# A fused FFN, state-space and FFN block on eight cores: loads of the first and last stage reordered, four z groups of each chunk moved into the scan

### What is the reference?

```python
x = x + 0.5 * layernorm(x) @ sign(Wf).T          # FFN 1
u = layernorm(x)                                 # attention part
xc = silu(causal_conv4(u @ Wx.T));  z = silu(u @ Wz.T)
b, c = xc @ Wb.T, xc @ Wc.T;  dt = softplus(xc @ Wdt.T + b_dt)
# scan over time: state = exp(dt*a) * state + dt*b (x) xc;  y = c . state
y = scan(xc, b, c, dt) + d_param * xc
y = groupnorm(y) * z          # mean and variance over the whole sequence, per head
x = x + y @ Wout.T
x = x + 0.5 * layernorm(x) @ sign(Wf).T          # FFN 2, same weight
```

### What does the change do?

The first x, the weights and the first three ring blocks are now issued from GpSimd's queue ahead of its constants, the ring blocks straight from the float32 weights, and the cast copy of Wb and Wc is issued with the load of the second chunk's x, which moves behind the sixth x group. From the second chunk on the last four z groups are issued inside the scan, one a subchunk. In the last chunk Wout is loaded in four parts, y and z of the first output chunk get loads of their own, its gates go into the tail, and its eight o groups into the last scan, two a subchunk.

```diff
-def scan_steps(m):
+def scan_steps(m, fill):
+
+
     out = []
     for su in range(NSUB):
         out += [("Bt", m, su), ("G", m, su, 0), ("G", m, su, 1)]
+        out += fill[su][0]
         out += [("D", m, su, 0), ("D", m, su, 1)]
         out += [("Y", m, su, j) for j in range(4)]
+        out += fill[su][1]
         if su + 2 < NSUB:
             out.append(("xt", m, su + 2))
     return out
 
 
 def main_steps(m):
+
+    held = KI - NFILL if m > 0 else KI
     groups = [("x", m, ot) for ot in range(LEAD)]
     for ot in range(LEAD, KI):
-        groups += [("z", m, ot - LEAD), ("x", m, ot)]
-    groups += [("z", m, ot) for ot in range(KI - LEAD, KI)]
-    scan = scan_steps(m - 1) if m > 0 else []
+        if ot - LEAD < held:
+            groups.append(("z", m, ot - LEAD))
+        groups.append(("x", m, ot))
+    groups += [("z", m, ot) for ot in range(KI - LEAD, held)]
...
-        if kind == "x" and ot in (4, 7, 10, 13) and m + 1 < NM:
-            out.append(("L1", m + 1, (ot - 4) // 3))
+        if kind == "x" and m == 0 and ot == 5:
+            out.append(("x0", 1))
+        if kind == "x" and m + 1 < NM:
+            when = (9, 11, 13, 15) if m == 0 else (4, 7, 10, 13)
+            if ot in when:
+                out.append(("L1", m + 1, when.index(ot)))
         if kind == "x" and ot in (4, 10) and m > 0:
             out.append(("xt", m - 1, ot // 10))
-        if kind == "z" and ot == KI - LEAD:
-            out += [("silu", m, KI - 1), ("xcst", m, 3)]
         if kind == "z" and ot % 2 == 1:
             out.append(("zst", m, ot // 2))
-    return out + scan
+        if m == NM - 1 and kind == "x" and ot in (9, 13):
+            out.append(("wout", (ot - 9) // 4))
+        if m == NM - 1 and kind == "x" and ot == 11:
+            out.append(("yl", 0))
+    last = [("silu", m, KI - 1), ("xcst", m, 3)]
+    if m == 0:
+        return out + last
+    fill = []
+    if m == NM - 1:
+        last += [("wout", 2), ("zl", 0)]
+    for su in range(NSUB):
+        z = [("z", m, held + 1 * su + q) for q in range(1)]
+        fill.append((z[0:1] + (last if su == 0 else []),
+                     z[1:] + ([("zst", m, z[-1][2] // 2)] if z[-1][2] % 2 == 1 else [])))
+    return out + scan_steps(m - 1, fill)
...
+    gate = [[("gate", 0, 2 * k), ("gate", 0, 2 * k + 1)] if not nxt else [] for k in range(8)]
...
+    out += [("dt", m), ("c1", m), ("b", m, 0)] + gate[0]
...
-            ("T2", 0, 3), ("x0", 1)]
+            ("T2", 0, 3)]
...
-    out = scan_steps(m) + [("yst", m, j) for j in range(4)]
-    out += [("gate", 0, ot) for ot in range(KI)]
-    out += [("sq", m, h) for h in range(HEADS)] + [("yl", 1), ("xl", 1), ("xl", 2)]
     gates = [[("gate", i, ot) for ot in range(KI)] for i in range(NM)]
-    for k in range(8):
-        out.append(("o", 0, k))
-        out += gates[1][2 * k:2 * k + 2]
-        if k % 2 == 1:
-            out.append(("L3", 0, k // 2))
-        if k == 5:
-            out.append(("R3", 0, 0))
-    out += [("yl", 2), ("R3", 0, 1), ("gq", 1), ("gn", 1)]
+    sq = [("sq", m, h) for h in range(HEADS)]
+
+    fill = []
+    for su in range(NSUB):
+        fill.append(([("o", 0, 2 * su)], [("o", 0, 2 * su + 1), ("L3", 0, su)]))
+    fill[1][1].append(("R3", 0, 0))
+    fill[2][1].extend(gates[1][0:6])
+    fill[3][0].extend(gates[1][6:12])
+    fill[3][1].extend(gates[1][12:16])
+    out = [("yl", 1), ("zl", 1), ("zl", 2)] + scan_steps(m, fill)
+    out += [("yst", m, j) for j in range(4)]
+    out += [("xl", 1), ("xl", 2), ("yl", 2), ("R3", 0, 1)]
...
+            if i == 0:
+                out.append(sq[k])
+            n = (0, 0, 0, 0, 1, 1, 2, 2)[k] if i == 0 else (0, 0, 1, 1, 2, 1, 2, 2)[k]
+            out += g[:n]
+            g = g[n:]
...
+        if i == 0:
+            out += [("zl", 3), ("gq", 1), ("gn", 1)]
...
+        if i + 4 < NM:
+            out.append(("zl", i + 4))
...
-        STEPS += [("wout",), ("yl", 0), ("xl", 0)]
+        STEPS += [("wout", 3), ("xl", 0)]
...
-            e.wait_ge(sem["wcast"], 16)
-            for w_ in range(NRING):
-                e.dma_start(out=wr[:, w_ * INNER:(w_ + 1) * INNER],
-                            in_=sp_wbc[w_ * 128:(w_ + 1) * 128, :]
-                            ).then_inc(sem[f"wb{w_}"], 16)
...
+                        if w_ == NRING:
+                            e.wait_ge(sem["wcast0"], 16)
+                        elif w_ == 8:
+                            e.wait_ge(sem["wcast1"], 16)
...
+            e.dma_start(out=xb[:].rearrange("p (a b) -> p a b", a=NT),
+                        in_=bass.AP(dx.tensor, 0, [[D, 128], [128 * D, NT], [1, D]])
+                        ).then_inc(sem["x0_ld"], 16)
+            for k in range(4):
+                e.dma_start(out=wf[:, k * 2 * D:(k + 1) * 2 * D],
+                            in_=dWf[:, k * 2 * D:(k + 1) * 2 * D]
+                            ).then_inc(sem[f"wf{k}"], 16)
+            for k in range(4):
+                for wname, dst, src in (("wx", wx, dWx), ("wz", wz, dWz)):
+                    e.dma_start(
+                        out=dst[:, k * KD * 512:(k + 1) * KD * 512], in_=src[k]
+                    ).then_inc(sem[f"{wname}{k}"], 16)
+            e.dma_start(out=wdt[:], in_=dWdt).then_inc(sem["wdt_ld"], 16)
+            for w_ in range(NRING):
+                e.dma_start(out=wr[:, w_ * INNER:(w_ + 1) * INNER],
+                            in_=dWbc[w_ * 128:(w_ + 1) * 128, :]
+                            ).then_inc(sem[f"wd{w_}"], 16)
...
                 if kind == "x0":
                     m = s[1]
-                    if m > 0:
-                        e.wait_ge(sem["x1_st"], 16 * m)
-                        e.wait_ge(sem["u2"], 4 * m)
+                    e.wait_ge(sem["x1_st"], 16 * m)
+                    e.wait_ge(sem["u2"], 4 * m)
                     e.dma_start(out=xb[:].rearrange("p (a b) -> p a b", a=NT),
                                 in_=bass.AP(dx.tensor, m * CH * D,
                                             [[D, 128], [128 * D, NT], [1, D]])
                                 ).then_inc(sem["x0_ld"], 16)
-                    if m == 0:
-                        for k in range(2):
-                            e.dma_start(
-                                out=wf[:, k * 4 * D:(k + 1) * 4 * D],
-                                in_=dWf[:, k * 4 * D:(k + 1) * 4 * D]
-                            ).then_inc(sem[f"wf{k}"], 16)
-                        for k in range(4):
-                            for wname, dst, src in (("wx", wx, dWx), ("wz", wz, dWz)):
-                                e.dma_start(
-                                    out=dst[:, k * KD * 512:(k + 1) * KD * 512], in_=src[k]
-                                ).then_inc(sem[f"{wname}{k}"], 16)
-                        e.dma_start(out=wdt[:], in_=dWdt).then_inc(sem["wdt_ld"], 16)
-                        e.dma_start(out=sp_wbc, in_=dWbc).then_inc(sem["wcast"], 16)
+                    if m == 1:
+
+                        e.dma_start(out=sp_wbc[NRING * 128:, :], in_=dWbc[NRING * 128:, :]
+                                    ).then_inc(sem["wcast0"], 16)
+                        e.dma_start(out=sp_wbc[0:NRING * 128, :], in_=dWbc[0:NRING * 128, :]
+                                    ).then_inc(sem["wcast1"], 16)
...
                 elif kind == "yl":
                     i = s[1]
                     if i == 0:
-                        e.wait_ge(sem["big"], NBIG[("x", NM - 1, KI - 1)] + 1)
+
+                        e.wait_ge(sem["big"], NBIG[("x", NM - 1, 7)] + 1)
+                        for j in range(4):
+                            e.wait_ge(sem[f"y_st{j}"], 16)
                     elif i == 1:
-                        e.wait_ge(sem["sq"], HEADS * NM)
+
+                        e.wait_ge(sem["sq"], HEADS * (NM - 1))
                         for j in range(4):
-                            e.wait_ge(sem[f"y_st{j}"], 16 * NM)
-                        for k in range(2):
-                            e.wait_ge(sem[f"z_st{k}"], 16 * 4 * NM)
+                            e.wait_ge(sem[f"y_st{j}"], 16 * (NM - 1))
                     else:
                         e.wait_ge(sem["big"], NBIG[("o", i - 2, 7)] + 1)
                     e.dma_start(out=ysl(ybuf(i), 0, KI * CH), in_=sp_y[i]
                                 ).then_inc(sem[f"yr{i % 2}"], 16)
+                elif kind == "zl":
+                    i = s[1]
                     if i == 0:
+                        e.wait_ge(sem["big"], NBIG[("x", NM - 1, KI - 1)] + 1)
                         for k in range(2):
                             e.wait_ge(sem[f"z_st{k}"], 16 * 4)
-                    e.dma_start(out=ysl(zbuf(i), 0, KI * CH), in_=sp_z[i]
-                                ).then_inc(sem[f"zr{i % 2}"], 16)
+                        e.dma_start(out=wx[:, KI * CH:2 * KI * CH], in_=sp_z[0]
+                                    ).then_inc(sem["zr0"], 16)
+                    elif i == 1:
```

(110 more changed lines are left out.)

### What did one profiled run look like?

One profiled execution on the slowest core, in us unless ns is written; L12 is line 12 of the kernel. 1 busy time (PEld: TensorE's weight loads), 2 busy tenths in 40 slices (PEclk: granted clock), 3 DMA queues, 4 the chain that ended last, 5 costly groups with the idle time before them and its releaser, 6 DMA issues.

```text
span 3027.9 us, 54271 instructions; the slowest of 8 cores (3020.3 to 3027.9 us)
## 1 busy us (share of the span) xinstructions
PE 2717.3 (90%) x16264; PEld 1392.3 (46%) x16264; DVE 1995.5 (66%) x3475; ACT 1552.1 (51%) x2814; POOL 348.7 (12%) x841
## 2 busy tenths in 40 slices
PE   3299999999999999999999999999856999999998
PEld 1044544545454454545455454545433444444444
DVE  2166677777767777676767777676646656666664
ACT  2166566565656656565665656566442433433441
POOL 1001120111112010111201111120210000000000
PEclk9599999999999999999999999999988999999999
DMA  8824433333443334333343334433563435535531
GB/s 142 133 74 124 123 109 112 119 107 102 117 124 112 109 116 108 104 109 114 101 124 117 109 95 126 123 102 105 134 175 138 157 136 194 170 136 182 183 117 77
DMA packets 243744, 375.22 MB, mean 124 GB/s; under 512 B 143292, under 2 KB 176132, under 8 KB 233604
## 3 DMA queue, kind: packets, MB, share of 16 engines
q1 hardware_dynamic: 228388, 268.69, 27.2%
q0 software_dynamic: 15072, 103.06, 14.7%
HBM read 223.10 MB, written 155.19 MB: 125 GB/s over the span
## 4 chain that ended last, share of the span: by engine, by line
PE 82%; DVE 6%; issue 5%; another core or an unknown queue 4%; DMA 2%; ACT 1%; DVEq 0%; SPq 0%; ACTq 0%; POOL 0%; POOLq 0%
PE pb L602 29%; PE pb L624 14%; PE pb L637 14%; PE pb L651 14%; DVE mg L1134 3%; PE pb L660 3%; PE pb L613 2%; PE pb L731 2%; DVE S L1181 1%; DMA wr<-sp_wbc 1%; PE pb L735 1%; PE pb L691 1%; PE pb L687 1%; PE pb L701 0%
## 5 line engine op out<-in xcount | busy, mean ns | idle before, releaser
L1041 DVE SCALAR_TENSOR_TENSOR acc<-xp,cwc,acc 128x512 f32<-128x512 bf16 x768 | 572.9, 751 | 216.7 <-ACT acc L826 78.8
L602 PE MATMUL pb<-uF,wx 128*128 128x512 bf16 x2048 | 483.1, 382 | 61.7 <-ACT acc L826 59.5
L624 PE MATMUL pb<-xc,wr 128*128 128x512 bf16 x2048 | 461.0, 380 | 22.2 <-DMA wr<-sp_wbc 22.2
L602 PE MATMUL pb<-uF,wz 128*128 128x512 bf16 x2048 | 479.0, 379 | 0.0
L637 PE MATMUL pb<-wf,uF 128*128 128x512 bf16 x2048 | 468.3, 381 | 3.6 <-ACT uF L810 3.6
L602 PEld LDWEIGHTS pb<-uF,wx 128*128 128x128 bf16 x2048 | 201.3, 98 | 306.6 <-issue 68.2
L810 ACT ACTIVATE uF<-pb 128x1024 bf16<-128x1024 bf16 x192 | 185.2, 1017 | 304.5 <-PE pb L660 303.4
L602 PEld LDWEIGHTS pb<-uF,wz 128*128 128x128 bf16 x2048 | 200.6, 98 | 242.3 <-issue 1.1
L624 PEld LDWEIGHTS pb<-xc,wr 128*128 128x128 bf16 x2048 | 197.4, 98 | 247.0 <-issue 24.5
L637 PEld LDWEIGHTS pb<-wf,uF 128*128 128x128 bf16 x2048 | 195.3, 98 | 220.2 <-issue 9.0
L651 PE MATMUL pb<-wz,wx 128*128 128x512 bf16 x1024 | 228.2, 383 | 37.4 <-DVE wx L1223 26.0
(11 more groups left out here) (131 smaller groups left out, 3125.5 us busy)
## 6 DMA issues: line engine op xcount, KB each, us to landing
wr<-sp_wbc SPq DMA_DIRECT2D x128, 512.0 KB, 3.4
sp_z<-zst SPq DMA_DIRECT2D x128, 256.0 KB, 2.4
sp_xc<-xc SPq DMA_DIRECT2D x64, 512.0 KB, 3.3
sp_y<-xc SPq DMA_DIRECT2D x64, 512.0 KB, 4.0
xb<-x POOLq DMA_DIRECT2D x16, 1024.0 KB, 12.7
sp_x<-xb SPq DMA_DIRECT2D x16, 1024.0 KB, 3.9
wx<-sp_y POOLq DMA_DIRECT2D x8, 2048.0 KB, 11.3
wx<-sp_z POOLq DMA_DIRECT2D x8, 2048.0 KB, 19.1
```

The lines of the kernel that those rows point to most:

```text
L602: mm = e.matmul(pb[:], w_[:, lo:lo + 128], uF[:, k * CH:(k + 1) * CH], start=(k == 0), stop=(k == KD - 1))
L624: mm = e.matmul(pb[:], wr[:, lo + k * 128:lo + (k + 1) * 128], xc[m % 2][:, k * CH:(k + 1) * CH], start=(k == 0), stop=(k == KI - 1))
L1041: e.scalar_tensor_tensor(out=acc[ot % 2][:], in0=xp[:, lo + k:lo + k + CH], scalar=cw[:, ot * 4 + k:ot * 4 + k + 1], in1=acc[ot % 2][:], o ...
```

### What were the times without the change?

| what | value |
|---|---|
| time, median of 3 runs | 3031.33 us (lowest 3029.93) |
| profiled execution: time, span of its slowest core | 3029.41 us, 3027.9 us |
| spans of the eight cores | 3020.3 to 3027.9 us |
| TensorE busy (mean granted clock) | 2717.3 us, 90% (0.979) |
| VectorE, ScalarE, GpSimd busy | 1995.5 us (66%), 1552.1 us (51%), 348.7 us (12%) |
| chain that ended last, by engine | TensorE 82%, VectorE 6%, issue 5%, another core or an unknown queue 4%, DMA 2%, ScalarE 1% |
| VectorE on that chain | mg (L1134) 3%, S (L1181) 1% |
| DMA | 375.22 MB, mean 124 GB/s |

### Did it help?

Faster: a run takes 2.7% less time than it did.

The changed kernel takes 2950.15 us (median of five executions). The ratio to the kernel before is 0.9731, 95% interval 0.9708 to 0.9755: about 81 us less, faster by 2.7%, and 73 us over the forecast. Executions in which a die ran at a lower clock (here one of the five) are left out of the comparisons; the other four took 2946.11 to 2953.45 us, median 2948.6, and the experiments' differences are counted from that median.

A forecast was written before the change was run, and what follows sets the result against it. TensorE was taken to bound nearly the whole kernel, so its idle time counts: beginning 72, scans 40 and output stage 42 us give 3031 - 154 = 2877 us, range 2825 to 2935.

The forecast's parts named there:

- the beginning: Start and first chunk's projections: 59.5 us wait gone, transposes about 9 us earlier, lowered clock about 4; together 72 us.
- the scans: TensorE's gaps in 15 scans, about 5 us each: held z groups fill half, 2.7 us a scan, 40 us.
- the end: Output stage: earlier Wout and y loads, gates in the tail, output chunk inside the last scan take 42 us.
- The half: Scans: estimated share of TensorE's idle time that held z groups win back, 2.7 us in each of 15 scans.
- The first half: First chunk's projections: moving the second chunk's x load and dropping the sync queue's wait removes all 59.5 us.
- The second half: Kernel start: loads issued ahead of the constants bring about 9 us, first transposes then starting at 39.5 us.
- The strongest way to a slower end: Scans: z group ahead of state products delays VectorE, stretching each of 15 by over 10 us; about 3040 us; slower 0.02.

### Why was the prediction wrong?

The direction was right, the size was not: 2877 us was forecast, 2950 measured, 81 us gained instead of 154. By the two profiles, 83 us apart, the gain has three parts: 14 us at the beginning (forecast 72), 38 us in the scans (forecast 40), 31 us at the end (forecast 42).

**The main cause of the gain is the held z groups.** With all z groups back among the x groups, and the rest of the change left in, the kernel took 2980 to 2981 us, 32 us more, and its 14 inner chunk periods took 1856 us instead of 1816. The forecast said 2.7 us a scan, half of TensorE's idle time there; the periods fell by 38.4 us over 14, 2.74 each. The half was an estimate, and that it came so close is in part luck; the way it gave held. The main part of a chunk is about 7 us shorter by the four groups; the scan, which holds them now, is only some 4 us longer, since they fill three of its four gaps, while VectorE's last convolution runs into the first (14 waits of 2.7 us).

**The step that failed is the beginning, forecast at 72 us and measured at 14.** It said that all of TensorE's 59.5 us wait in the first chunk's projections should go, and that issuing the loads ahead of the constants should bring 9 us. The first half took away the wait's cause rightly: the load of the second chunk's x no longer stands behind the cast copy of Wb and Wc (this is read from the trace; which of the two edits did it was not run). But the cast, 4 MB, was only moved, to 104 us, where the first chunk stores its xc and z. Queued whole it held the z stores, whose two buffers then stopped ScalarE and TensorE for 27.8 us, with a mean granted clock of 0.59 meanwhile. The forecast gave the moved cast no price. The second half had the wrong sign. The 13 small constants now share the DMA engines with the weights; the last landed 37.7 us after its issue, and the first transposes began at 58.0 us instead of 39.5. So 18.5 us and 27.8 us were paid out of the 59.5.

The runs bear this out, with limits. With the constants ahead of the loads the first transposes came at 37.6 us, and the time fell by 13 us, but the stores then met the weights as well and waited 38 us. With the cast's packets cut from 32 KB to 4 KB the wait fell only to 21.9 us. With the constants ahead and the cast handed out in blocks of 4 KB packets the stores' wait with the cast fell to 4.9 us and the time to 2920 us, 28 us under the changed kernel, though three blocks that went out together cost a new wait of 8.3 us. So some 28 of the 73 us missing are shown to come from how these loads are ordered, cut and paced. What the rest of the beginning would give if no store met a bulk load was not run.

**The end of the kernel, forecast at 42 us, gave 31, by other ways than the forecast said.** The forecast took its 42 us from TensorE's idle time between the last dt group and the first output chunks, by loading Wout and y earlier and moving gates and output groups forward. From the 15th dt group to the first FFN 2 group only 10.2 us were won: loading Wout, y and z inside the last chunk stretched that chunk's period from 131.9 to 148.1 us, and 26.4 us were won behind it. With these loads put back behind the main part the period was 128.6 us, ScalarE's 24.9 us of waiting for z stores there were gone, the way from there to FFN 2 was 23 us longer, and the time was 2952 us. So the early loads are worth about 3 us, less than the changed kernel's own executions differ (2946 to 2953 us): no gain from them is shown. The other 21.0 us came from the period of the output chunks, 44.9 us before and 43.3 now, where 14 waits for gated y, 21.6 us together, are gone. The forecast had no term for that. It comes neither from the held groups nor from the early loads, for without either of them this stretch still took 647 us. That the new order of gates and z loads does it is read from the trace; it was not run by itself.

**The range**, 2825 to 2935 us, was reasoned from the scans alone. Scans that give nothing or all 82 us make 2917 or 2835 us; for the beginning, where most was lost, and the end it left 18 us at the upper side.

**The strongest way to a slower end**, scans longer by over 10 us beyond what the main part loses, did not come: the scans grew by some 4 us, 2.7 less than the main part lost. By its own terms, 3031 less 72 and 42 and plus 15 times 10, it would have made about 3067 us and not the 3040 it names.

### What carries over to other kernels?

A bulk load that is taken off one wait has to run somewhere: before counting a wait as gone, look which small transfers run where the load now runs, and whether a double buffer hangs on them. Keep small loads that gate the start ahead of bulk loads (worth 13 us here), and hand out a bulk copy in pieces that something paces: three blocks whose step had nothing to wait for went out at once here and cost a wait of 8.3 us. Filling TensorE's gaps beside a chain on another engine with independent groups paid here; about half of the gap came back, 2.7 of about 5 us a scan.

### What did the hardware show?

The DMA engines gave the two queues turns packet by packet, not byte by byte: 96 packets against 96 in 24 us, with cast packets of 32 KB (but for 16 tiny ones) and store packets of 1 KB; 394 against 394 in 16 us at 4 KB and 1 KB. The Trainium skill, "DMA: Bandwidth & Descriptors", section "Queues, rings and completion order", says that each engine goes round its queues at the granularity of packets; the trace agrees, with these counts. So as long as the other queue has work, a transfer's delay is about the number of its own packets and of those ahead of it on its queue, at the pace that the other queue's packets set: with the 32 KB packets the stores moved 4 packets a microsecond (96 in 24 us), with the 4 KB ones 25 (394 in 16 us). At 4 a microsecond the 512 packets of one xc store would need 128 us, an estimate from that pace; the cast was done first, and then 688 packets of the sync queue moved in 4 us. That a contiguous cast moves in packets of 32 KB, and that a store in 1 KB rows is slow beside them for the number of its packets and not for its bytes, had not been expected.
